# Three PSUM banks for the units, three for single heads' scores, another order of steps, and the maxima's rows sent by SP

### What is the reference?

```python
x = layernorm(x + attention(x))    # x: 16 sequences x 256 positions x 256, float32
x = layernorm(x + moe(x))          # 16 experts, the best 2 of each token

def attention(x):                  # 16 heads of 16
    q, k, v = (x @ w.T + b for w, b in ...)
    q, k = rope(q), rope(k)
    probs = softmax(q @ k.T * 16 ** -0.5)
    return (probs @ v) @ out_w.T + out_b

def moe(x):
    p = sigmoid(x @ gate_w.T); p = p / p.sum(-1)
    w, idx = top_k(p, 2); w = w / w.sum(-1)
    gate, up = split(x @ gate_up_proj)
    return sum over the two experts of w * ((silu(gate) * up) @ down_proj)
```

### What does the change do?

The units go to three banks: the two of `ps_unit` and the fourth of `ps_score`; the list names each unit's step, half of the step, lag and bank. The scores use the other three banks in rotation, one head in each; `exp` handles one head of 512 values a partition where it handled a pair of 1024. The units, and the work of DVE, ACT and POOL, stand in another order. `maxima_twice` goes from ACT to DVE, and the DMA of the maxima's rows from ACT's queue to SP's, between the stack planes.

```diff
 UNITS = [
-    (0, "vv1", 3), (0, "pv3", 4),
-    (1, "mt1", 3), (1, "tr0", 4),
-    (2, "tr1", 4), (2, "qk0", 0),
-    (3, "at", 4),
-    (4, "pv0", 3), (4, "op0", 4),
-    (5, "op1", 4), (5, "mt0", 2),
-    (6, "pv1", 3), (6, "ps", 5), (6, "qk1", 0),
-    (7, "vv0", 2), (7, "pv2", 3),
+    (0, 0, "vv0", 3, 0), (0, 1, "vv1", 3, 1),
+    (1, 0, "mt1", 3, 2), (1, 1, "pv3", 4, 0),
+    (2, 0, "qk0", 0, 1), (2, 1, "tr0", 4, 2),
+    (3, 0, "tr1", 4, 0), (3, 1, "pv0", 3, 2),
+    (4, 0, "mt0", 2, 0), (4, 1, "qk1", 0, 2),
+    (5, 0, "at", 4, 1), (5, 1, "pv1", 3, 0),
+    (6, 0, "op0", 4, 1), (6, 1, "op1", 4, 2),
+    (7, 0, "ps", 5, 0), (7, 1, "pv2", 3, 1),
 ]
-BANK = {name: n % 2 for n, name in enumerate(NAMES)}
+BANK = {u[2]: u[4] for u in UNITS}
+        UNIT_BANKS = (6, 7, 3)
+        def score_bank(b, head):
+            return banks[(H * b + head) % 3]
...
             # TensorE, scores of one head
-                if 8 * b + pair >= 2:
-                    pe.wait_ge(s_exp, 8 * b + pair - 1)
+                if H * b + head >= 3:
+                    pe.wait_ge(s_exp, H * b + head - 2)
...
             # TensorE, the loop over steps
+                    for half in range(2):
+                        if runs(i, 3):
+                            scores(i - 3, 2 * step + half)
+                        if runs(i, 2):
+                            max_scores(i - 2, 2 * step + half)
+                        for s, h, name, lag, _ in UNITS:
+                            if (s, h) == (step, half) and runs(i, lag):
+                                fill(i, name)
...
             # SyncE, among the stack planes
+                if runs(i, 3):
+                    maxima_rows(i - 3, 1)
...
+                if runs(i, 2):
+                    maxima_rows(i - 2, 0)
...
             # ScalarE
-                    if step == 4 and runs(i, 3):
-                        pv_out(i - 3, 0)
...
+                    if step == 2 and runs(i, 4):
+                        pv_out(i - 4, 3)
+                    elif step == 5 and runs(i, 2):
+                        maxima_high(i - 2, 0)
                     if runs(i, 3):
-                        exp(i - 3, step)
+                        exp(i - 3, 2 * step)
...
+                    elif step == 5:
+                        if runs(i, 0):
+                            high_plane(i, 0)
+                    elif step == 6:
+                        if runs(i, 3):
+                            pv_out(i - 3, 1)
+                    if runs(i, 3):
+                        exp(i - 3, 2 * step + 1)
...
+                    elif step == 5:
+                        if runs(i, 4):
+                            turned_out(i - 4, "at", attnT[:])
+                    elif step == 6:
                         if runs(i, 0):
                             exchange(i, 1)
...
             # VectorE
                     if runs(i, 2):
                         reduce_head(i - 2, 2 * step)
+                    if step == 2:
+                        if runs(i, 3):
+                            maxima_split(i - 3, 1)
+                    elif step == 3:
+                        if runs(i, 5):
+                            best_experts(i - 5)
+                    elif step == 4:
                         if runs(i, 4):
                             weigh(i - 4, 1)
+                    elif step == 5:
                         if runs(i, 0) and i not in BY_DVE:
-                            turn_cos(i, 0)
+                            turn_cos(i, 1)
...
                     if runs(i, 2):
                         reduce_head(i - 2, 2 * step + 1)
+                        if step % 4 == 3:
+                            maxima_twice(i - 2, step // 4)
...
                     elif step == 2:
                         if runs(i, 5):
                             best_chances(i - 5)
+                        if runs(i, 0) and i not in BY_DVE:
+                            turn_cos(i, 0)
+                    elif step == 3:
+                        if runs(i, 5):
+                            pick(i - 5)
+                        if runs(i, 4):
+                            weigh(i - 4, 0)
...
                     elif step == 5:
                         if runs(i, 2):
                             maxima_split(i - 2, 0)
```

More of the change, by code:

```diff
@@ L52 @@
 UNITS = [
-    (0, "vv1", 3), (0, "pv3", 4),
-    (1, "mt1", 3), (1, "tr0", 4),
-    (2, "tr1", 4), (2, "qk0", 0),
-    (3, "at", 4),
-    (4, "pv0", 3), (4, "op0", 4),
-    (5, "op1", 4), (5, "mt0", 2),
-    (6, "pv1", 3), (6, "ps", 5), (6, "qk1", 0),
-    (7, "vv0", 2), (7, "pv2", 3),
-]
-NAMES = [u[1] for u in UNITS]
-LAG = {u[1]: u[2] for u in UNITS}
-BANK = {name: n % 2 for n, name in enumerate(NAMES)}
[8 rows of a table added]
+]
+NAMES = [u[2] for u in UNITS]
+LAG = {u[2]: u[3] for u in UNITS}
+BANK = {u[2]: u[4] for u in UNITS}
 TAKEN_IN = {name: 2 if name[:2] in ("vv", "op") else 1 for name in NAMES}
@@ L224, in build @@
         emptied = {n: sem(f"emptied_{n}") for n in NAMES}
-        s_score, s_exp = sem("score_pair_filled"), sem("exp_pair_done")
+        s_score, s_exp = sem("score_head_filled"), sem("exp_head_done")
         s_max, s_red = sem("max_head_filled"), sem("max_head_reduced")
@@ L259, in unit @@
         def unit(name, dt=F32):
-            bank = ps_unit[:, BANK[name], :]
+            bank = banks[UNIT_BANKS[BANK[name]]]
             return bank if dt == F32 else bank.bitcast(dt)
@@ L331, in _, with maxima_rows @@
                 sp.dma_start(dst, src).then_inc(s_w, 16)
+            def maxima_rows(b, g):
+                was_emptied(sp, b, f"mt{g}")
+                sp.dma_start(stacks[QROWS:SROWS, b % 3, 0, 8 * g:8 * g + 8, :], mT[:, g, :]).then_inc(s_mrows[g], 16)
             for i in range(ITERATIONS):
@@ L339, in _ @@
                     if i >= 4:
-                        sp.wait_ge(s_score, 8 * (i - 3))
-                    for l in range(3):
+                        sp.wait_ge(s_score, H * (i - 3))
+                    for l in range(2):
                         stack_plane(sp, i - 1, 0, l)
+                if runs(i, 3):
+                    maxima_rows(i - 3, 1)
+                if runs(i, 1):
+                    stack_plane(sp, i - 1, 0, 2)
                 if runs(i, 3):
@@ L347, in _ @@
                 if runs(i, 1):
-                    for l in range(1 if i - 1 in BY_ACT else 0, 3):
+                    for l in range(1 if i - 1 in BY_ACT else 0, 2):
                         stack_plane(sp, i - 1, 1, l)
+                if runs(i, 2):
+                    maxima_rows(i - 2, 0)
+                if runs(i, 1):
+                    stack_plane(sp, i - 1, 1, 2)
                 for n, at in enumerate(WGU_AT):
@@ L361, in _ @@
                 if i == B + 1:
-                    sp.wait_ge(s_score, 8 * (B - 2))
+                    sp.wait_ge(s_score, H * (B - 2))
                     sp.dma_start(wdn, down.rearrange("e p h -> p e h")).then_inc(s_experts, 16)
@@ L476, in _ @@
             for i in range(ITERATIONS):
-                if runs(i, 1):
-                    split(i - 1, 0)
+                if runs(i, 5):
+                    scale_and_shift(i - 5)
+                if runs(i, 1) and i - 1 not in BY_DVE:
+                    split(i - 1, 1)
                 if i == 2:
@@ L484, in _ @@
                     residual(i - 4)
-                if runs(i, 1) and i - 1 not in BY_DVE:
-                    split(i - 1, 1)
                 if runs(i, 6):
                     place_rows(i - 6, 0)
-                if runs(i, 6):
-                    place_rows(i - 6, 1)
                 if runs(i, 0):
@@ L494, in _ @@
                     running_sums(i - 5)
-                if runs(i, 4):
-                    scale_and_shift(i - 4)
+                if runs(i, 6):
+                    place_rows(i - 6, 1)
+                if runs(i, 0):
+                    split(i, 0)
                 if runs(i, 0) and i not in BY_DVE:
@@ L522, in empty, with exp @@
                 nc.scalar.copy(dst, src).then_inc(emptied[name], 1)
[L524 to L527, removed]
+            def exp(b, head):
+                pair = head // 2
+                act.wait_ge(s_score, H * b + head + 1)
+                if head % 2 == 0 and pair >= 4:
                     act.wait_ge(filled[f"pv{(pair - 4) // 2}"], b + 1)
-                elif b >= 1:
+                elif head % 2 == 0 and b >= 1:
                     act.wait_ge(filled[f"pv{(pair + 4) // 2}"], b)
-                nc.scalar.activation(probs[:, slot], ps_score[:, pair % 2], ACT.Exp, scale=SCALE).then_inc(s_exp, 1)
+                nc.scalar.activation(probs[:, pair % 4, 2 * (head % 2):2 * (head % 2) + 2],
+                                     score_bank(b, head).rearrange("p (k t) -> p k t", k=ST), ACT.Exp, scale=SCALE
+                                     ).then_inc(s_exp, 1)
             def exchange(b, j):
@@ L548, in high_plane @@
                 nc.scalar.copy(planes[:, b % 2, two, 0], rope_a[:, two]).then_inc(s_high[j], 1)
```

(131 more changed lines are left out.)

24 lines of the change are left out of this document (1 added, 23 removed).

### What does the profiler show before the change?

How to read it: one execution, slowest core, us unless ns; L and a number is a source line. 1 busy time by engine, 2 the same in 40 slices (tenths; PEclk the granted TensorE clock), 3 DMA queues, 4 the chain that set the end, 5 groups by cost and what they waited for, 6 DMA issues and landing times.

```text
span 627.9 us, 13545 instructions
## 1 busy us (share of the span) xinstructions
PE 534.3 (85%) x3803; PEld 394.3 (63%) x3803; DVE 386.1 (61%) x1155; ACT 335.9 (53%) x769; POOL 379.8 (60%) x471
## 2 busy tenths in 40 slices
PE   7688889889889889889898898843699999999792
PEld 6555656656656566566566555522588888887582
DVE  3667468677677677676686687443255555555362
ACT  2106566657657657657657666740355555542053
POOL 7516637668768768768768771464155555656153
PEclk9679999999999999999999999996799999999797
DMA  9623344454454354354343354116355555553983
GB/s 297 190 74 91 92 125 115 120 171 129 135 141 129 101 143 118 106 148 118 88 135 102 83 151 158 52 44 179 107 162 162 166 161 164 164 162 107 337 333 134
DMA packets 97864, 89.42 MB, mean 142 GB/s; under 512 B 8608, under 2 KB 88224, under 8 KB 97408
## 3 DMA queue, kind: packets, MB, share of 16 engines
q1 hardware_dynamic: 88464, 67.62, 36.9%
q0 software_dynamic: 6864, 18.82, 10.1%
q10 hardware_dynamic: 2464, 2.11, 1.3%
HBM read 40.08 MB, written 27.10 MB: 107 GB/s over the span
## 4 chain that ended last, share of the span: by engine, by line
PE 62%; DVE 15%; issue 7%; SPq 4%; DMA 4%; ACT 3%; POOL 3%; ACTq 2%; POOLq 0%; DVEq 0%
PE ps_score L1171 11%; PE ps_unit L1034 8%; PE ps_unit L1055 7%; DVE negmax L731 6%; PE ps_max L1019 5%; PE ps_unit L1185 5%; PE ps_score L1007 5%; PE ps_unit L1072 4%; DVE rope_a L739 3%; PE ps_score L1163 3%; PE ps_unit L1039 3%; SPq L308 2%; PE ps_score L1198 2%; DVE mT L749 2%; PE ps_max L1179 1%
## 5 line engine op out<-in xcount | busy, mean ns | idle before, releaser
L731 DVE TENSOR_REDUCE negmax<-ps_max 128x2 f32<-128x512 f32 x256 | 172.3, 683 | 87.2 <-PE ps_max L1019 85.5
L531 ACT ACTIVATE probs<-ps_score 128x1024 f32<-128x1024 f32 x128 | 130.2, 1021 | 23.9 <-PE ps_score L1007 21.0
L505 POOL DMA_INDIRECT ys_dram<-planes,answer_i x79 | 75.7, 959 | 71.3 <-issue 47.1
L1019 PE MATMUL ps_max<-stacks 96*128 96x256 bf16 x512 | 99.0, 275 | 10.0 <-DVE negmax L731 8.9
L430 POOL TENSOR_TENSOR rope_b<-rope_b,cst 128x512 f32<-128x512 f32 x30 | 38.3, 1278 | 77.6 <-ACT rope_b L540 77.4
L1055 PE MATMUL ps_unit<-probs,V 128*32 128x256 f32 x1024 | 68.5, 385 | 18.1 <-ACT rope_b L540 16.9
L1171 PE MATMUL ps_score<-wgu,V 128*128 x316 | 82.2, 383 | 0.0
L1007 PE MATMUL ps_score<-stacks 98*128 98x256 bf16 x512 | 77.3, 273 | 1.5 <-DMA stacks<-mT 1.5
L422 POOL DMA_INDIRECT xs_dram<-x,slot_i x64 | 63.3, 989 | 18.4 <-issue 17.2
L1019 PEld LDWEIGHTS ps_max<-stacks 96*128 96x128 bf16 x512 | 44.3, 98 | 44.0 <-DVE negmax L731 19.7
L1034 PE MATMUL ps_unit<-xT_b,wqk 128*128 128x256 f32 x240 | 61.0, 399 | 4.8 <-ACT rope_b L540 1.8
(11 more groups left out here) (167 smaller groups left out, 973.9 us busy)
## 6 DMA issues: line engine op xcount, KB each, us to landing
stacks<-planes SPq DMA_DIRECT2D x372, 64.0 KB
probs<-xs_dram SPq DMA_DIRECT2D x79, 129.0 KB, 2.2
xT_b<-in_xT SPq DMA_DIRECT2D x16, 256.0 KB, 2.9
wgu<-in_gup SPq DMA_DIRECT2D x8, 512.0 KB, 5.3
xn<-in_x SPq DMA_DIRECT2D x16, 256.0 KB
stacks<-ys_dram SPq DMA_DIRECT2D x3, 1024.0 KB, 11.3
wgu<-ys_dram SPq DMA_DIRECT2D x3, 1024.0 KB, 13.1
out<-x SPq DMA_DIRECT2D x6, 512.0 KB, 3.2
```

The lines of the kernel that those rows point to most:

```text
L505: pool.indirect_dma_start(out=ys_dram, out_offset=bass.IndirectOffsetOnAxis(ap=answer_i[:, u4:u4 + 1], axis=0), in_=yb[:, u4, :], in_offse ...
L531: nc.scalar.activation(probs[:, slot], ps_score[:, pair % 2], ACT.Exp, scale=SCALE).then_inc(s_exp, 1)
L731: V_.tensor_reduce(negmax[:, :, h // 8, h % 8], ps_max[:, h % 2], X, ALU.max, negate=True).then_inc(s_red, 1)
L1019: mm = T.matmul(ps_max[:, head % 2, qt, :], stacks[0:QROWS, b % 3, 0, head, qt * P:(qt + 1) * P], stacks[0:QROWS, b % 3, 1, head, :], star ...
```

### How fast was the old version?

| what | value |
|---|---|
| time, median of 3 | 627.48 us |
| time of the profiled execution | 629.67 us |
| its span in the trace | 627.9 us |
| busy share: PE, DVE, ACT, POOL | 85%, 61%, 53%, 60% |
| stretch 100 to 350 us, each 50 us: PE busy | 44.5 to 45.0 us |
| the same: DVE, ACT, POOL busy | 35.9 to 36.4, 31.6 to 33.0, 34.4 to 38.2 us |
| granted TensorE clock from 55 to 385 us | 1.00 |
| starts of the transposes of L1066, 4 in each of 14 turns | first 78.6 us, last 382.4 us |
| single lengths: copy to max_twice, `pick` | 0.21 us, 0.21 us |
| copy of 512 values a partition by ACT (L522, attnT) | 0.60 us |

### Did it help?

Run time went up by 20.1%.

The changed kernel takes 754.71 us (median of 4 runs, 750.0 to 757.7), the kernel before 628.09 us beside it: a ratio of 1.201, 95% interval 1.193 to 1.210. The profiled execution spans 755.7 us, 127.8 us more than the one before.

A forecast was written before the change was run, and what follows sets the result against it. The prediction took TensorE to bound the attention loop: 5.4 us of new bank waits less 1.7 us removed, +3.7 us a turn, +48 us over 13 turns, a little off for earlier queues; 668 us, 80% range 630 to 698.

The forecast's parts named there:

- The sum: Attention loop: 5.4 us of new bank waits less 1.7 us removed, +3.7 us a turn, +48 us over 13 turns.
- The wait before the unit pv0: Bank of tr0: DVE first reduces head 7, copies twice, picks and weighs tr0; 1.8 us a turn.
- all matmuls were counted at the full clock: Attention loop: the forecast's sum has only bank waits added and removed, with no term for a lower TensorE clock.
- TensorE sets the pace: Attention loop: TensorE busy some 45 of every 50 us, a turn about 23.4 us; its in-order list makes waits add up.
- Four units (pv0, mt0, pv1, op1): Attention loop: each waits for work freeing its bank: 1.8, 1.35, 1.1 and about 1.2 us, 5.4 us a turn.
- The start-up and the end: Outside the loop: no cost added; sums behind the loop stay, a little taken off for queues that start earlier.
- The third bank gives back 1.7 us a turn at most: Waits before pv2 (16.9 us) and tr1 (7.5 us) go: at most 1.7 us a turn, about 23 us.
- ACT's load stays about even: ACT in the loop: 16 shorter exponentials against 8, less the copies and DMA issues that leave it.
- SP's queue could add some: SP's queue, with the maxima's rows between the planes, could add some more time; no size given.
- The faster side, if VectorE has enough lead: Releases fall under TensorE's other work, only removed waits show: near 610 us; chance of faster by over 0.5% 0.14.

### Why was the prediction wrong?

The forecast was slower, 668 us with a range of 630 to 698; measured were 754.7 us, beside 628.1 for the kernel before. The side was right, and so were the places where TensorE would wait. The sum was not: it gave a turn 3.7 us more, and a full turn took 8.7 us more (32.5 against 23.8). Two steps of it failed. The wait before the unit pv0 was put at 1.8 us and is 3.5 in every full turn; and all matmuls were counted at the full clock, while after that wait TensorE runs at half of it, which costs 3.3 us a turn.

The main cause of the measured outcome is the order of the lists on VectorE and ScalarE, which makes TensorE wait for banks in every turn, made worse by the clock that falls after the longest wait. In the changed kernel TensorE waits 102.3 us for four banks (25.3 us for two before). With only those two engines' lists rearranged, so that what frees a bank comes before what waits for TensorE's newest maxima or scores, and with the banks, the units' places and SP's DMAs of the change kept, the kernel took 644.3 us, 110 us less than the change, and a full turn took 24.3 us, close to the 23.8 of the kernel before.

Point by point:

- *TensorE sets the pace, and its list is in order, so waits add up.* Right: VectorE waits 193.9 us for maxima and ScalarE 247.6 us for scores, both TensorE's.
- *Four units (pv0, mt0, pv1, op1) stand too close behind the work that frees their bank.* Right in every place: the prediction gave 1.8 us to pv0, 1.35 to mt0, 1.1 to pv1 and 1.2 to op1; the trace has 44.1 us in 14 turns, 19.7 in 14, 24.2 in 15 and 14.3 in 12, that is 3.15, 1.4, 1.6 and 1.2 us on average. The bank waits of before, which the third bank was to remove, are gone or nearly so.
- *"Before pv0 ... reduce head 7 (0.68), copy twice (0.21), pick (0.21) and weigh tr0 (0.24 + 0.42): 1.8 us."* This term failed: 3.15 us on average, 3.52 in the full turns. The copy's length was taken from ScalarE (0.21 us). On VectorE it stood right where a POOL multiplication started, and took 1.28 us there; with the copy back on ScalarE the wait fell by 1.08 us a turn and the kernel by 33.5 us, to 721.3. The rest is VectorE's own delay: the cosine products and the reduction of head 6 still ran when the maxima of head 7 were there. The prediction allowed for that before pv1, not before pv0.
- *The sum, +3.7 us a turn over 13 turns.* A full turn takes 8.7 us more. Waiting gives 5.4 of it (TensorE is idle 7.9 us a turn, 2.5 before). The other 3.3 us are TensorE's clock, which the sum left out altogether: the same matmuls keep it busy 24.6 us a turn, 21.3 before. The clock had stood at 1.00 through the loop, and the prediction counted the matmuls behind the waits at that speed. After the wait before pv0 the granted clock was 0.50 for about 7 or about 10 us of each full turn. With matmuls filled into the waits, the waits kept, the clock stayed at 1.00 and the kernel took 719.8 us: the half clock alone is worth 35 us. The Trainium skill, TensorE: Matmul & The Clock Gate, section "HAM oscillation — how this bites in real kernels", tells of a loop whose engine is back at its lower clock after each wait for data; the trace agrees, with a wait for a bank in the place of one for data. And the 13 turns were too few: 16 sequences pass through the loop, and their scores take 122.4 us more in all.
- *The start-up and the end were not in the sum.* Rightly: up to the first scores the changed kernel takes 4.0 us more, behind the last ones 1.4.
- *The third bank gives back 1.7 us a turn at most.* With the banks and single heads alone the kernel took 624.7 us, 0.5% less than before: the old waits went, and shorter ones took most of their place.
- *ACT's load stays about even, SP's queue could add some.* Right: ScalarE is busy 339.5 us against 335.9, and the only wait of TensorE for the rows that SP now sends is 3.6 us, once. With the two lists rearranged, and the other waits gone, it grows to 16.8 us, about as much as that kernel's span is still longer than before (16.6).
- *The faster side, if VectorE has enough lead.* It has none where it would matter, since its reduction has to wait for the maxima that TensorE issues just before it stands.

### What carries over to other kernels?

A buffer more buys nothing if the instruction that frees it stands, in its engine's list, behind one that waits for the newest work of the engine that wants it: read, for every wait, what stands ahead of the release, and put the release first. Add the delay that the freeing engine already has, and take an instruction's length from the engine and the neighbours it will have. If a change makes TensorE's waits longer (here from at most 1.3 us for a bank, where the clock stayed full, to 3.5 us once a turn), read the granted clock behind them, and price the work there at the lower clock too.

### What did the runs show of the hardware?

- A copy of 128 x 32 values on VectorE took 0.18 us by itself and 1.28 us once in each full turn, where a POOL multiplication had begun 0.01 to 0.02 us earlier; in the turn at 283 us both ended within 0.03 us of each other (284.43 and 284.46). With the lists rearranged, where the POOL instruction had begun 0.65 us earlier (at 150.22 us), the copy took 0.55 us and ended 0.04 us behind it. The Trainium skill, SBUF — State Buffer, section "Who interferes with whom", says that such a copy can need the ports that VectorE shares with GpSimd, and that whoever comes second is blocked until the first is done. The trace agrees.
- In the turn shown the granted clock stayed at half for about 10 us (0.50 from 286 to 295, 1.00 from 296), though TensorE was busy 6.59 of the 8 us from 286 to 294; the two levels are 1.2 and 2.4 GHz. Kept busy with useless products, TensorE finished its useful ones earlier: 719.8 us against 754.7.
